# A selective scan in four directions: one more state of sixteen through the staged path, and the sum of the second pair of directions moved from TensorE to VectorE

## The diff under test

- State 13 joins TURNED: ten of sixteen states are staged and six are direct.
- The events around the reuse of banks 6 and 7 move: dx about one state later, d 0.85 of a state later, dt from 3.9 to 3.3 states ahead of its run, and the second pair's x and xt a little.
- In the second pair the identity matmuls are left out. At the chunk's end VectorE adds the banks to the stored sum of the first pair (`add_pairs`) in place of ScalarE's copy, 4.95 steps behind the chunk; for the last chunk it does so inside the layer norm's statistics.
- The D*U matmuls are issued at state 8 of the chunk's first run instead of ahead of state 0; the first transposes of every chunk now have start=True.

```diff
-TURNED = (0, 1, 3, 4, 6, 7, 9, 10, 12)
+TURNED = (0, 1, 3, 4, 6, 7, 9, 10, 12, 13)
...
     for run in range(1, STEPS1 // N, 2):
-        ev.append((N * run + N + 3.40, ("y", run // 2)))
+        if run < STEPS1 // N - 1:
+            ev.append((N * run + N + (3.40 if run < HALVES else 4.95), ("y", run // 2)))
...
-            times = (ahead - 5.95 + 0.95 * late, ahead - 5.3 + 0.7 * late, ahead + 3.1, ahead + 6.1, ahead + 8.3)
+            times = (ahead - 4.97, ahead - 4.45, ahead + 3.1, ahead + 6.1, ahead + 8.3)
         ev += [(when, (kind, run)) for kind, when in zip(("dx", "d", "e", "l", "t"), times)]
-        ev.append((-2.6 if run == 0 else at - (2.95 if run == HALVES - 2 else 3.9), ("dt", run)))
+        ev.append((-2.6 if run == 0 else at - (2.95 if run == HALVES - 2 else 3.3), ("dt", run)))
...
-    ev += [(at - 4.95, ("x", 1, 0)), ...
+    ev += [(at - 4.8, ("x", 1, 0)), ...
-           (at + N - 5.97, ("xt", 1)), (at + N + 10.0, ("sk",))]
+           (at + N - 5.5, ("xt", 1)), (at + N + 10.0, ("sk",))]
@@ PE, kind "z"
-                        if run >= HALVES:
-
-                            pe.wait_ge(ys_ld[c], 16 * 4)
-                            for b in range(0, LB, 4):
-                                pe.matmul(ps[:, 4 + b // 4, :], ident[:, :], ysum[:, b:b + 4, c * P:(c + 1) * P],
-                                          start=True, stop=False, skip_group_check=True)
-                            pe.wait_ge(sk_sb, 1)
-                            for b in range(LB):
-                                pe.matmul(ps[:, 4 + b // 4, (b % 4) * P:(b % 4 + 1) * P], U[:, c, b * P:(b + 1) * P],
-                                          skip[:, c * P:(c + 1) * P], start=False, stop=False, skip_group_check=True)
+                    if run >= HALVES and run % 2 == 0 and n == N // 2:
+
+                        pe.wait_ge(sk_sb, 1)
+                        for b in range(LB):
+                            pe.matmul(ps[:, 4 + b // 4, (b % 4) * P:(b % 4 + 1) * P], U[:, c, b * P:(b + 1) * P],
+                                      skip[:, c * P:(c + 1) * P], start=False, stop=False, skip_group_check=True)
...
-                                       start=run < HALVES and run % 2 == 0 and n == 0 and b % 4 == 0,
+                                       start=run % 2 == 0 and n == 0 and b % 4 == 0,
@@ ScalarE
-                if kind == "y":
+                if kind == "y" and ev[1] < NC:
@@ VectorE
+            def add_pairs(done):
+
+                c = done - NC
+                v.wait_ge(y_ps, 2 * N * (done + 1))
+                v.wait_ge(ys_ld[c], 16 * 4)
+                part = ysum[:, :, c * P:(c + 1) * P]
+                v.tensor_tensor(part, banks(4).rearrange("p (b c) -> p b c", b=LB), part, ALU.add).then_inc(y_sb, 1)
+
...
+                if kind == "y" and ev[1] >= NC:
+                    add_pairs(ev[1])
...
                 if kind == "ln0":
 
-                    v.wait_ge(y_sb, NC + u + 1)
+                    if u == NC - 1:
+                        add_pairs(2 * NC - 1)
+                        v.drain()
```

More of the change, by code:

```diff
@@ L194, in scan_order @@
         at, ahead = N * run, N * (run - 1)
-        late = run == HALVES
         if run == 0:
@@ L200, in scan_order @@
         else:
-            times = (ahead - 5.95 + 0.95 * late, ahead - 5.3 + 0.7 * late, ahead + 3.1, ahead + 6.1, ahead + 8.3)
+            times = (ahead - 4.97, ahead - 4.45, ahead + 3.1, ahead + 6.1, ahead + 8.3)
         ev += [(when, (kind, run)) for kind, when in zip(("dx", "d", "e", "l", "t"), times)]
-        ev.append((-2.6 if run == 0 else at - (2.95 if run == HALVES - 2 else 3.9), ("dt", run)))
+        ev.append((-2.6 if run == 0 else at - (2.95 if run == HALVES - 2 else 3.3), ("dt", run)))
     at = N * (HALVES - 2)
-    ev += [(at - 4.95, ("x", 1, 0)), (at - 3.98, ("x", 1, 1)), (at - 3.9, ("xe", 1, 0)), (at - 3.3, ("xe", 1, 1)),
+    ev += [(at - 4.8, ("x", 1, 0)), (at - 3.98, ("x", 1, 1)), (at - 3.9, ("xe", 1, 0)), (at - 3.3, ("xe", 1, 1)),
            (at - 1.6, ("cb", 1)), (at - 1.0, ("W", 1)), (at + 0.5, ("Bl", 2)), (at + 1.5, ("Bl", 3)),
-           (at + N - 5.97, ("xt", 1)), (at + N + 10.0, ("sk",))]
+           (at + N - 5.5, ("xt", 1)), (at + N + 10.0, ("sk",))]
     return [e for _, e in sorted(ev, key=lambda pe: pe[0])]
@@ L1159, in _ @@
                     act.activation(drive, drive, ACT.Ln, bias=1.0).then_inc(dt_ln, 1)
-                if kind == "y":
+                if kind == "y" and ev[1] < NC:
                     done = ev[1]
                     act.wait_ge(y_ps, 2 * N * (done + 1))
-                    act.activation(ysum[:, :, (done % NC) * P:(done % NC + 1) * P], banks(4).rearrange("p (b c) -> p b c", b=LB),
+                    act.activation(ysum[:, :, done * P:(done + 1) * P], banks(4).rearrange("p (b c) -> p b c", b=LB),
                                    ACT.Copy).then_inc(y_sb, 1)
```

## What the kernel has to compute

```python
def step(h, inp):
    dtt, ut, bt, ct = inp
    dA = jnp.exp(dtt[..., None] * A)
    h = h * dA + (dtt * ut)[..., None] * bt[:, :, None, :]
    y = jnp.einsum('bkdn,bkn->bkd', h, ct)
    return (h, y)
...
ys = ys + Ds.reshape(K, D)[None, :, :, None] * u
y0 = ys[:, 0]
y2 = ys[:, 2][..., ::-1]
yt = ys[:, 1] + ys[:, 3][..., ::-1]
yt = jnp.transpose(yt.reshape(B, D, W, H), (0, 1, 3, 2)).reshape(B, D, L)
return y0 + y2 + yt
```

## The kernel as it stood

| | |
|---|---|
| median of 3 runs | 1143.1 us (1142.63 to 1144.02) |
| profiled execution | 1145.39 us |
| span of its slowest core (core 2) | 1143.6 us |
| spans of the eight cores | 1133.0 to 1143.6 us |
| PE busy | 952.9 us (83%) |
| VectorE (DVE) busy | 858.3 us (75%) |
| ScalarE (ACT) busy | 714.6 us (62%) |
| GpSimd (POOL) busy | 677.6 us (59%) |

### Profiler output for the unedited kernel

The page is one execution under the profiler, slowest core; times in us unless marked ns, Lnnn a source line. Parts: engine busy times, 40 slices in busy tenths (PEclk is TensorE's granted clock), DMA queues, the critical chain, the costliest instruction groups (busy, mean ns, idle before and its releaser), DMA issues.

```text
span 1143.6 us, 15170 instructions; the slowest of 8 cores (1133.0 to 1143.6 us)
## 1 busy us (share of the span) xinstructions
PE 952.9 (83%) x5559; PEld 567.0 (50%) x5585; DVE 858.3 (75%) x785; ACT 714.6 (62%) x1386; POOL 677.6 (59%) x306
## 2 busy tenths in 40 slices
PE   5798799988999678877779778787788777889998
PEld 3344222222233456665557556566566556754444
DVE  3365666888783599999999998998998997841412
ACT  0232367756862498899878988889899781204310
POOL 2475055554830079999979897997998994000000
PEclk9898999999999879999999998999998998989999
DMA  6598300000000199566577655755656503100001
GB/s 181 144 259 189 82 1 1 5 1 1 26 1 1 46 290 319 175 223 199 169 200 213 214 170 171 229 179 174 188 169 215 163 24 141 72 1 1 1 0 56
DMA packets 64872, 139.83 MB, mean 122 GB/s; under 512 B 15081, under 2 KB 29433, under 8 KB 64669
## 3 DMA queue, kind: packets, MB, share of 16 engines
q1 hardware_dynamic: 64797, 138.84, 40.5%
HBM read 123.91 MB, written 14.91 MB: 121 GB/s over the span
## 4 chain that ended last, share of the span: by engine, by line
PE 51%; DVE 21%; DVEq 9%; issue 8%; ACT 4%; DMA 3%; POOL 1%; SPq 1%; POOLq 0%; ACTq 0%
DVE R L1569 13%; DVEq L1565 8%; PE ps L896 7%; PE ps L749 7%; PE ps L673 4%; PE ps L679 4%; PE ps L870 3%; PE ps L737 3%; PE ps L736 3%; PE ps L984 3%; PE ps L721 2%; PE ps L668 2%; DVE nmx L1449 2%; DMA qk_scratch<-R 2%; PE ps L786 1%
## 5 line engine op out<-in xcount | busy, mean ns | idle before, releaser
L1317 POOL TENSOR_TENSOR R<-R 128x1024 f32<-128x1024 f32 x192 | 448.7, 2370 | 74.8 <-DVE R L1569 74.6
L1569 DVE TENSOR_TENSOR_SCAN R<-R,ps 128x1024 f32<-128x1024 f32 x192 | 428.3, 2273 | 22.6 <-PE ps L679 8.8
L1173 ACT ACTIVATE R<-R,negA 128x1024 f32<-128x1024 f32 x192 | 225.6, 1200 | 36.3 <-DVE R L1569 35.0
L1153 ACT ACTIVATE R<-ps,R 128x128 f32<-128x128 f32 x856 | 234.4, 409 | 16.1 <-PE ps L679 16.1
L679 PE MATMUL ps<-ident,R 128*128 128x128 f32 x1056 | 153.3, 292 | 101.3 <-DVE R L1569 83.6
L896 PE MATMUL ps<-ident,R 128*128 128x128 f32 x1536 | 211.0, 283 | 4.8 <-POOL R L1317 4.8
L679 PEld LDWEIGHTS ps<-ident,R 128*128 128x128 f32 x1056 | 124.2, 149 | 134.5 <-DVE R L1569 103.4
L896 PEld LDWEIGHTS ps<-ident,R 128*128 128x128 f32 x1536 | 184.3, 147 | 10.5 <-POOL R L1317 6.7
L1292 POOL TENSOR_TENSOR R<-R 128x1024 f32<-128x1024 f32 x45 | 114.0, 2533 | 107.6 <-ACT R L1092 104.6
L1068 ACT ACTIVATE R<-ps 128x1024 f32<-128x1024 f32 x96 | 95.8, 1023 | 64.5 <-PE ps L737 62.9
L1449 DVE TENSOR_REDUCE nmx<-ps 128x1 f32<-128x512 f32 x128 | 85.1, 686 | 39.2 <-PE ps L721 35.7
(11 more groups left out here) (201 smaller groups left out, 1063.3 us busy)
## 6 DMA issues: line engine op xcount, KB each, us to landing
R<-c_scratch SPq DMA_DIRECT2D x192, 512.0 KB, 4.8
R<-qk_scratch SPq DMA_DIRECT2D x36, 256.0 KB, 5.9
qk_scratch<-R SPq DMA_DIRECT2D x6, 768.0 KB, 8.9
shift_scratch<-R SPq DMA_DIRECT2D x1, 3840.0 KB, 19.9
R<-shift_scratch SPq DMA_DIRECT2D x1, 3840.0 KB, 14.5
R<-in_w_qkvo SPq DMA_DIRECT2D x2, 1152.0 KB, 14.1
R<-in_x SPq DMA_DIRECT2D x3, 512.0 KB, 5.3
b_scratch<-R SPq DMA_DIRECT2D x2, 768.0 KB, 4.1
```

The lines of the kernel that those rows point to most:

```text
L1153: ins = act.activation(staged[at % STAGED][:, b * P:(b + 1) * P], ps[:, 6 + b // 4, (b % 4) * P:(b % 4 + 1) * P], ACT.Copy, scale=b_turned ...
L1173: act.activation(decay[i % DECAYS], dt[:, i // N % 3, :], ACT.Exp, scale=negA[:, col:col + 1]).then_inc(a_sb, 1)
L1317: pool.tensor_tensor(state[i % HELD], state[i % HELD], rows_c[n], ALU.mult).then_inc(hc_sb, 1)
L1569: v.tensor_tensor_scan(h, a, b, 0.0, ALU.mult, ALU.add).then_inc(h_sb, 1)
```

## Measured

Change in run time: -0.49%.

The changed kernel took 1138.07 us, against 1143.99 us of the kernel before in the same comparison; the ratio is 0.9951 (95% interval 0.9936 to 0.9965), some 5.6 us less. The forecast was 10.6 us less. Times here are medians of all executions, while a ratio compares only the executions in the faster of the two states that a program on all eight cores shows, so a ratio is not the quotient of the two medians.

What follows compares the result with a forecast made beforehand. In the scan all four engines are close to full, and VectorE sets the pace between chunk boundaries. Terms -7 - 9 + 3 + 2.4 + 0.1 give about -10.5 us, so 1132.5 us, range 1124 to 1142.

Steps and rivals of the forecast that it cites:

- VectorE sets the pace between the boundaries: In the scan between chunk boundaries VectorE is the pacer, busy 46.48 of 47 us and 46.71 of 47.6 us.
- Only half of VectorE's 14.5 us would come through, because ScalarE fills up: In the scan, VectorE's removed products save 14.5 us, but ScalarE's added pieces and growing waits leave -7 us.
- The boundary stalls, -9 us: At chunk boundaries, without identity matmuls and with D*U moved, -9 us of VectorE's 4.8 + 3.4 + 3.4 us stalls go.
- D*U +3 us: D*U matmuls on PE, moved to state 8, delay a B there and cost +3 us.
- adds +2.4 us: VectorE's two adds inside the scan, 1.2 us each, cost +2.4 us.
- The way to the other side, ScalarE as the pacer with 2 us more in each run: ScalarE, refilling three staged buffers behind a later dt, waits 2 us more in twelve runs: about 1150 us; slower 0.09.

Runs made afterwards that it cites:

- run 10: Not an experiment: one of the scan's twelve runs of sixteen states, starting a chunk of the second pair; 48.1 us before the change, 45.7 us after.
- run 11: Not an experiment: the last of the scan's twelve runs of sixteen states, counted to the end of the last scan; 44.1 us before the change, 42.8 us after.
- run 0: Not an experiment: the first of the scan's twelve runs of sixteen states; 44.8 us before the change, 45.0 us after, means over the cores.

## Looking back

### Why the prediction was right in its direction and twice too large in its size

**The cause of the measured outcome.** The tenth staged state, whose drive comes from ScalarE and PE in place of a VectorE product, takes 1.21 us of VectorE's work out of every run of sixteen states, 14.5 us in all, and the twelve runs of the scan together became only 5.8 us shorter (551.8 to 546.0 us, means of the eight cores). Three groups of runs make up this sum. The quiet runs (5, 7, 9 and 11) returned the whole product and a little more, 44.3 to 43.0 us a run, 5.6 us together. The first five runs grew by 4.7 us together: in run 3, in which the second pair's x projection is done, PE's work between the transposes of two scans made VectorE wait 7.19 us ahead of state 13, and the run went from 52.0 to 56.0 us; in runs 0, 1, 2 and 4 new waits ahead of the same state, 0.8 to 1.7 us each, used up the product. The three runs that start a chunk of the second pair (6, 8 and 10) fell by 5.0 us together, of which 3.6 us are their products. With the staging alone the kernel took 0.9923 (0.9882 to 0.9965) of the time before and the scan 546.2 us; with the new sum and D*U place alone 0.9979 (0.9945 to 1.0013) and 549.8 us; with both 0.9951 (0.9936 to 0.9965) and 546.0 us. So the staging makes the gain, and the new sum adds nothing measurable to it.

**VectorE sets the pace between the boundaries: held.** It is busy 42.52 of 43.1 us in a quiet run after, as it was 46.48 of 47 us before.

**Only half of VectorE's 14.5 us would come through, because ScalarE fills up: near in size, wrong in its cause.** The term was -7 us, and the staging alone gave -5.6 us of the scan. The feared cause didn't show: the quiet runs returned all of the product, with ScalarE busy 41.98 of 43.1 us. It had room, because before it spent 36.3 us waiting ahead of its decays, 35.0 of them for VectorE, and after only 10.2 us. The decays in the page before:

```profile
L1173 ACT ACTIVATE R<-R,negA 128x1024 f32<-128x1024 f32 x192 | 225.6, 1200 | 36.3 <-DVE R L1569 35.0
```

What took the rest was PE. The event dx, PE's four matmuls that project dt for a coming run, had to move one state later, since it writes the banks that the tenth staged state still reads, and it now stands between the transposes for states 12 and 13. In run 3 it came to stand there together with x: PE's dx, a wait of 1.81 us for ScalarE, x and one output, some 9 us against 2.3 us of VectorE's work. With only the first half of x moved behind the transposes of state 13, run 3 took 52.5 us and the kernel 0.9897 (0.9851 to 0.9943) of the time before. That dx alone makes the smaller waits of runs 0, 1, 2 and 4 is read from the order on PE and was not tested; in runs 5, 7 and 9 the same order cost nothing. I had read the moved times in the diff as a squeeze on ScalarE and had not written down what lies on PE between two scans' transposes. That the size came near is luck: with the staging alone the quiet runs gave 5.6 us and runs 6, 8 and 10 gave 6.0 us, all of their products and more, and the first five runs took 5.9 us back.

**The boundary stalls, -9 us, D*U +3 us, adds +2.4 us, together -3.6 us: the step that failed most in size.** The part of the change that these terms stand for gave -2.0 us of the scan by itself and -0.2 us on top of the staging. The waits ahead of state 6 of runs 6, 8 and 10 were 3.52, 3.24 and 4.01 us in the mean of the cores and became 0, 2.34 and 1.80, which is -6.6 us and not -9, and 1.9 us of it came with the staging alone. The first boundary has ScalarE's copy behind it, and its wait went entirely. At the other two the sum moved to VectorE, behind the fifth scan of the next chunk, and PE, which must have the banks back before it may write the first output of the chunk, stood idle 2.69 us for it. With the add one state earlier these two waits were gone, the two runs fell by 4.1 us together, and the kernel took 0.9871 (0.9827 to 0.9915) of the time before. I had counted the adds by their own 1.2 us of VectorE and not by what PE would wait for them. D*U cost a little more than its price of 3 us: the wait ahead of state 13 is 1.93 and 1.78 us in runs 6 and 8, where it is none with the staging alone, and there is none in run 10 in either kernel. So -6.6 + 3.7 + 2.4 = -0.5 us stand in place of -3.6 us, and these terms miss by 3.1 us of the 4.8 us that lie between the forecast and the 5.8 us of the scan.

**The way to the other side, ScalarE as the pacer with 2 us more in each run: did not come.** The quiet runs are 43.0 us long in all eight cores (run 11 42.8 us).

**The slowest core.** The time is that of the slowest core, and state 13 has less margin than the states that were staged before. In run 0 dx stands between the transposes for states 12 and 13, as in runs 1 to 9. In core 5 PE did it at the half clock, and VectorE waited 5.03 us; in core 2 at the full clock, and it waited 0.7 us. PE in core 5, then in core 2 (timelines after):

```profile
429.25 1.91 PE L679 MATMUL ps<-ident,R 128*128 128x128 f32 x8
431.09 3.78 PE L835 MATMUL ps<-R,w_dt 12*128 12x512 f32 x4
434.80 1.97 PE L892 MATMUL ps<-ident,R 128*128 128x128 f32 x8
```

```profile
427.78 1.04 PE L679 MATMUL ps<-ident,R 128*128 128x128 f32 x8
428.74 1.98 PE L835 MATMUL ps<-R,w_dt 12*128 12x512 f32 x4
430.65 1.09 PE L892 MATMUL ps<-ident,R 128*128 128x128 f32 x8
```

Their granted clocks while they did it, core 5 and then core 2 (busy us of PE, PEld, DVE, ACT, POOL, then the clock):

```profile
432.00:436.00 4.00, 4.00 (x10) 1.87 (x9) 1.58 (x1) 2.36 (x4) 4.00 (x3) 0.50 1.00 274
```

```profile
428.00:432.00 4.00, 4.00 (x24) 2.59 (x23) 4.00 (x2) 3.76 (x6) 4.00 (x3) 1.00 1.03 324
```

Two cores of eight had such a wait of 5 us in this execution (core 5 in run 0, core 6 in run 2), and they are the two slowest, 1137.7 and 1137.3 us, where the others lie at 1123.6 to 1130.7. In four of the other five executions, too, core 5 or core 6 was the slowest, at 1134.6 to 1136.9 us, so this may be more than the chance of one execution; why it is these two stays open. With the staging alone two other cores had the same wait of 5 us in run 0, one of them the slowest at 1139.3 us. With the add one state earlier no core had one and all lie within 1121.8 to 1126.9 us; how much of that kernel's lead over the changed one beyond the 4.1 us is this chance, one profiled execution of each does not settle.

In the scan the records of the clock hold two levels alone, 0.50 and 1.00, or 1.2 and 2.4 GHz. The Trainium skill (TensorE: Matmul & The Clock Gate, "What's actually happening") says that the gate knows these two states and that activity releases the throttle. The 3.78 us against 1.98 us for the same four matmuls agree with the two levels. The same page of the Trainium skill ("The mechanism", on what overlaps) has it that matmuls start and end strictly in program order; run 3 agrees, as the transposes for state 13 waited for x (4.37 us), which nothing but its place in the order put ahead of them.

### What to carry to other kernels

When a change moves an event by one slot of a software pipeline, write down for the special iterations too what each engine then has between two deliveries to the engine that sets the pace: in one run of twelve some 9 us of PE's work stood against a scan of 2.3 us, and moving one piece of it gave 3.5 us back. Work handed to another engine costs more than its own time where a third engine must have its result before going on: the add cost 1.2 us of VectorE, and its place by one state 2 us a chunk. An engine that is 90% busy may still have room, if most of its waits are for the very engine that is being relieved. And two parts of a change need not add up: alone they gave 5.6 and 2.0 us of the scan, together 5.8 us.

### What the hardware showed that was not expected

- PE's half clock comes and goes inside stretches in which it is mostly busy: in the changed kernel, at 424 to 428 us, core 5 had PE busy 2.45 of 4.00 us at 1.00 and fell to 0.61 in the next 4 us, while core 2, busy 2.28 of 4.00 us, stayed at 1.00. With the same program the same work thus falls on either level in different cores.
- Taking away an idle of 2.69 us on PE did not bring the clock back in the stretch behind it: it was 0.50 at 777 to 781 us with the idle, and 0.50 at 774 to 777 us with the add one state earlier and no idle.
- ScalarE's staged pieces, mean 409 ns each in the page before and 451 ns after, took 234.4 us for 856 and 265.7 us for 952, or 0.274 and 0.279 us each of busy time, so the mean length of one overlapping piece says little on its price.
- The profiled execution of the changed kernel shows a third value of the granted clock, 0.81, but only outside the scan: in stretches of 5.5 to 15.2 us ahead of 122 us in all eight cores, and of 4.5 to 15.2 us behind 1011 us in four of them. PE was busy all the time there (14.50 of 14.50 us in core 0 at 1011.5 to 1026 us). The first scan began no later for it, at 397.1 us in the mean of the cores against 398.2 us before, and no other profiled execution here shows that value, the kernel before included.
